# Constants ahead of x, x by tiles, and the first tile's projection weights through SBUF

### What is the reference?

```python
x = x + _L0_attn_ref(_layernorm(x, axis=-1), ...)   # phase A of the kernel
x = x + _L0_ffn_ref(_layernorm(x, axis=-1), ...)    # phase B
x = x + _L1_attn_ref(_layernorm(x, axis=-1), ...)   # phase C
x = x + _L1_ffn_ref(_layernorm(x, axis=-1), ...)    # phase D

def _mamba_fwd(x, norm_scale, w_in, conv_weight, conv_bias, A_log, dt_bias, w_out):
    residual = x
    xn = x * jax.lax.rsqrt(jnp.mean(x * x, axis=-1, keepdims=True) + EPS) * norm_scale
    proj = xn @ w_in                                 # gate, ssm_in, dt_raw, B, C
    conv = conv_bias + sum((conv_weight[k] * xp[:, k:k + T, :] for k in range(D_CONV)))
    h = jax.nn.silu(conv)
    ...                                              # scan over time with exp(A*dt), B, C
    y = y * jax.nn.silu(gate)
    return residual + y @ w_out
```

### What does the change do?

- The convolution weights `convT` come packed from the host as [128, 64] instead of [2048, 4], so that the transfer is one row per partition.
- The identity and the five constants are issued first on SyncE, then x in four transfers of one tile each: tiles 0 and 1 at once, tiles 2 and 3 after the first tile's weight stores. SyncE and GpSimd no longer wait for the start; ScalarE waits for the tile of x that it reads.
- For tile 0, GpSimd's queue casts each weight group from DRAM straight into the ring buffer in SBUF. SyncE stores it from there to the scratch; tiles 1 to 3 load from the scratch as before. A ring buffer is filled again when TensorE has multiplied with it and its store has landed. The loads are issued five ahead of everything, two after the residual additions, then two after each `halo` copy.
- The cast of the output weights `wo` is issued after the first tile's convolutions; the waits for `caus` and `sel` come later.
- The first group's matmul k waits for block k of the normalised x, no longer for all eight.

```diff
@@ a_sp @@
-    e.dma_start(b.scw[:].rearrange("p (c k) -> p c k", c=16),
-                d.convT.rearrange("(c p) k -> p c k", p=128)).then_inc(*g.initA.up())
+    e.dma_start(b.scw[:], d.convT).then_inc(*g.initA.up())
...
-    for i in range(NT):
+    x_load(e, g, 0)
+    x_load(e, g, 1)
+    for n in range(NGI):
+        e.wait_ge(*g.wic[n % NRI].at(n))
+        e.dma_start(d.wab[n], b.wi[n % NRI][:]).then_inc(*g.was[n % NRI].up(n))
+    x_load(e, g, 2)
+    x_load(e, g, 3)
+    for i in range(1, NT):
         for n in range(NGI):
             u = i * NGI + n
-            if i == 0 and n % 5 == 0:
-                e.wait_ge(*g.cast_a[n // 5].at("cast"))
+            if i == 1 and n < NRI:
+                for m in range(NGI - NRI, NGI):
+                    e.wait_ge(*g.was[m % NRI].at(m))
...
+def x_load(e, g, i):
+    e.dma_start(g.xr[:].rearrange("p (c t) -> p c t", c=KC)[:, :, i * TN:(i + 1) * TN],
+                g.x_in.rearrange("(c p) t -> p c t", p=128)[:, :, i * TN:(i + 1) * TN]).then_inc(*g.xin[i].up("x"))
@@ a_pool @@
+    a_p_load(e, g, range(NRI))
     e.dma_start(b.caus[:], d.caus).then_inc(*g.cast_m.up())
     e.dma_start(b.el[64:128, :], d.sel).then_inc(*g.cast_m.up("all"))
-    for n in range(7):
-        e.dma_start(d.wab[n * 5:(n + 1) * 5], d.wA[n * 5:(n + 1) * 5]).then_inc(*g.cast_a[n].up("cast"))
-    e.dma_start(d.wob, d.wo).then_inc(*g.cast_b.up("all"))
...
-    e.wait_ge(*g.cast_m.at("all"))
     a_p_res(e, g, 0, range(KC))
+    a_p_load(e, g, range(NRI, NRI + 2))
...
             e.tensor_copy(hal, raw[:, TN:TN + 3]).then_inc(*POOL.up("A", "halo", i, c))
+            if i == 0:
+                a_p_load(e, g, range(NRI + 2 + 2 * c, min(NGI, NRI + 4 + 2 * c)))
+            if i == 0 and c == 4:
+                e.wait_ge(*g.cast_m.at("all"))
...
+        if i == 0:
+            e.dma_start(d.wob, d.wo).then_inc(*g.cast_b.up("all"))
...
+def a_p_load(e, g, groups):
+    for n in groups:
+        if n >= NRI:
+            e.wait_ge(*g.PE.at("A", "in", 0, n - NRI))
+            e.wait_ge(*g.was[n % NRI].at(n - NRI))
+        e.dma_start(g.b.wi[n % NRI][:], g.dA.wA[n]).then_inc(*g.wic[n % NRI].up(n))
@@ a_pe @@
-            e.wait_ge(*g.wid[u % NRI].at(u))
-            if n == 0:
+            e.wait_ge(*(g.wid[u % NRI].at(u) if i else g.wic[n % NRI].at(n)))
+            if n == 0 and i:
                 e.wait_ge(*DVE.at("xn", "A", i, KC - 1))
...
             for k in range(KC):
+                if n == 0 and i == 0:
+                    e.wait_ge(*DVE.at("xn", "A", 0, k))
@@ sync, gpsimd @@
-            e.dma_start(g.xr[:].rearrange("p (c t) -> p c t", c=KC),
-                        g.x_in.rearrange("(c p) t -> p c t", p=128)).then_inc(*g.init0.up())
             e.dma_start(g.sid[:], g.identf).then_inc(*g.init0.up("all"))
-            start_wait(e, g)
...
-            start_wait(e, g)
```

More of the change, by code:

```diff
@@ L85, in ln_a_cast @@
     j = LN_ORDER.index((ph, i))
-    if c == 0 and ph != "A":
-        e.wait_ge(*g.DVE.at(*X_READY[ph, i]))
+    if c == 0:
+        e.wait_ge(*(g.xin[i].at("x") if ph == "A" else g.DVE.at(*X_READY[ph, i])))
     for sq in (0, 1):
@@ L244, in a_dram @@
     d.wA = nc.dram_tensor("A_wA", [NGI, 128, 1024], F32, kind="ExternalInput").ap()
-    d.convT = nc.dram_tensor("A_convT", [DI, 4], F32, kind="ExternalInput").ap()
+    d.convT = nc.dram_tensor("A_convT", [128, 64], F32, kind="ExternalInput").ap()
     d.cbT = nc.dram_tensor("A_cbT", [128, 16], F32, kind="ExternalInput").ap()
@@ L293, in a_sp @@
             e.dma_start(b.wi[u % NRI][:], d.wab[n]).then_inc(*g.wid[u % NRI].up(u))
-        if i > 0:
-            a_sp_wo(e, g, i - 1)
+        a_sp_wo(e, g, i - 1)
     a_sp_wo(e, g, NT - 1)
+def x_load(e, g, i):
+    e.dma_start(g.xr[:].rearrange("p (c t) -> p c t", c=KC)[:, :, i * TN:(i + 1) * TN],
+                g.x_in.rearrange("(c p) t -> p c t", p=128)[:, :, i * TN:(i + 1) * TN]).then_inc(*g.xin[i].up("x"))
 def a_sp_wo(e, g, i):
@@ L1722 @@
         ("cast_b", "cast_b", 16), ("cast_m", "cast_m", 16)]
-RINGS = [("wid", NRI), ("wod", 2), ("cast_a", 7), ("wsd", 4), ("wgd", NRD), ("cast_e", 6), ("cast_f", 6), ("cast_c", 5), ("fin", 8)]
+RINGS = [("wid", NRI), ("wod", 2), ("wic", NRI), ("was", NRI), ("xin", NT), ("wsd", 4), ("wgd", NRD), ("cast_e", 6), ("cast_f", 6), ("cast_c", 5), ("fin", 8)]
 def start_wait(e, g):
@@ L1751, in write_program @@
         g.cast_b, g.cast_m = (counts["cast_" + n] for n in "bm")
-        g.wid, g.wod, g.cast_a, g.wsd, g.wgd, g.cast_e, g.cast_f, g.cast_c, g.fin = ([counts[f"{n}{m}"] for m in range(size)] for n, size in RINGS)
+        g.wid, g.wod, g.wic, g.was, g.xin, g.wsd, g.wgd, g.cast_e, g.cast_f, g.cast_c, g.fin = ([counts[f"{n}{m}"] for m in range(size)] for n, size in RINGS)
         g.x_in = nc.dram_tensor("x_in", [D, T], F32, kind="ExternalInput").ap()
@@ L1873, in _prep_inputs @@
         A_wA=np.ascontiguousarray(wA),
-        A_convT=np.ascontiguousarray(np.asarray(inputs["L0_attn_conv_weight"], f32).T),
+        A_convT=np.ascontiguousarray(np.asarray(inputs["L0_attn_conv_weight"], f32).reshape(4, 16, 128).transpose(2, 1, 0)
+                                     .reshape(128, 64)),
         A_cbT=np.ascontiguousarray(np.asarray(inputs["L0_attn_conv_bias"], f32).reshape(16, 128).T),
```

### What does the profiler show before the change?

How to read it: one execution, slowest core, us unless ns; L and a number is a source line. 1 busy time by engine, 2 the same in 40 slices (tenths; PEclk the granted TensorE clock), 3 DMA queues, 4 the chain that set the end, 5 groups by cost and what they waited for, 6 DMA issues and landing times.

```text
span 2580.7 us, 31127 instructions; the slowest of 8 cores (2563.4 to 2580.7 us)
## 1 busy us (share of the span) xinstructions
PE 1969.0 (76%) x9235; PEld 854.0 (33%) x9235; DVE 1160.6 (45%) x1668; ACT 863.8 (33%) x1461; POOL 309.2 (12%) x338
## 2 busy tenths in 40 slices
PE   0037576587668887129899999998767899999999
PEld 0012232232223333004334444443323344444444
DVE  0044874864677873456663133344424523132311
ACT  0034344334434531546553342342333230303010
POOL 1022431440342440000000000000000000000000
PEclk9979679798879999559999999999989999999999
DMA  8962102112302313876432111692000282424241
GB/s 182 110 105 79 36 6 81 53 46 75 90 25 75 111 49 106 289 243 199 121 120 66 33 34 33 81 116 67 1 0 1 39 204 68 130 99 132 97 144 69
DMA packets 75441, 233.18 MB, mean 90 GB/s; under 512 B 10000, under 2 KB 10256, under 8 KB 73232
## 3 DMA queue, kind: packets, MB, share of 16 engines
q1 hardware_dynamic: 65504, 187.86, 23.6%
q0 software_dynamic: 9776, 43.32, 12.7%
HBM read 266.08 MB, written 34.34 MB: 116 GB/s over the span
## 4 chain that ended last, share of the span: by engine, by line
PE 61%; DVE 12%; ACT 7%; issue 7%; another core or an unknown queue 5%; DMA 5%; POOL 1%; DVEq 0%; ACTq 0%; SPq 0%; POOLq 0%
PE pB_pk L1218 8%; PE pB_pk L1196 7%; PE pA_pk L914 7%; PE pD_pk L1713 6%; PE pD_pk L1691 6%; PE pD_pk L1699 6%; PE pC_pk L1475 4%; PE pA_pk L760 3%; DMA pB_ws<-B_W 3%; PE pC_pk L1504 3%; PE pC_pk L1548 2%; ACT ln_xq L92 2%; DVE pA_cv L614 1%; DMA sid<-identf 1%
## 5 line engine op out<-in xcount | busy, mean ns | idle before, releaser
L914 PE MATMUL pA_pk<-ln_xn,pA_wi 128*128 128x512 bf16 x1120 | 269.1, 402 | 39.7 <-DMA pA_wi<-A_wab_scr 27.2
L1218 PE MATMUL pB_pk<-pB_hb,pB_w 128*128 128x512 bf16 x1024 | 230.2, 386 | 15.0 <-DVE xr L1159 12.4
L1196 PE MATMUL pB_pk<-ln_xn,pB_w 128*128 128x512 bf16 x1024 | 228.6, 381 | 3.9 <-DVE pB_w L1046 3.9
L1691 PE MATMUL pD_pk<-ln_xn,pD_ring 128*128 128x512 bf16 x768 | 181.4, 379 | 0.0
L1699 PE MATMUL pD_pk<-ln_xn,pD_ring 128*128 128x512 bf16 x768 | 181.4, 379 | 0.0
L372 POOL TENSOR_TENSOR pA_el<-pA_hl,pA_el 64x512 bf16<-64x512 bf16 x128 | 165.4, 1292 | 115.3 <-PE pA_pk L800 80.7
L1653 ACT ACTIVATE pD_sg<-pD_pk 128x512 bf16<-128x512 f32 x96 | 57.0, 597 | 360.6 <-PE pD_pk L1691 360.6
L1669 DVE TENSOR_TENSOR pD_hb<-pD_sg,pD_pk 128x512 bf16<-128x512 bf16 x96 | 65.9, 687 | 244.8 <-PE pD_pk L1699 156.3
L104 PE MATMUL pA_pk<-ln_xq,ln_ones 128*128 128x512 bf16 x64 | 26.1, 415 | 196.1 <-ACT ln_xq L92 191.7
L914 PEld LDWEIGHTS pA_pk<-ln_xn,pA_wi 128*128 128x128 bf16 x1120 | 113.0, 103 | 187.3 <-issue 73.4
L1713 PE MATMUL pD_pk<-pD_hb,pD_wd 128*128 128x512 bf16 x768 | 166.4, 379 | 0.0
(11 more groups left out here) (187 smaller groups left out, 2716.8 us busy)
## 6 DMA issues: line engine op xcount, KB each, us to landing
pB_ws<-B_W SPq DMA_DIRECT2D x128, 512.0 KB, 4.7
pD_ring<-D_wgu_scr SPq DMA_DIRECT2D x96, 512.0 KB, 3.8
pA_wi<-A_wab_scr SPq DMA_DIRECT2D x140, 256.0 KB, 2.6
pA_wo<-A_wob_scr SPq DMA_DIRECT2D x32, 512.0 KB, 3.8
D_wgu_scr<-D_wgu POOLq DMA_DIRECT2D x6, 2048.0 KB, 87.2
A_wab_scr<-A_wA POOLq DMA_DIRECT2D x7, 1280.0 KB, 60.9
xr<-x_in SPq DMA_DIRECT2D x1, 8192.0 KB, 28.8
x_out<-xr SPq DMA_DIRECT2D x8, 1024.0 KB, 6.4
```

The costliest lines, as they stand in the source:

```text
L914: mm = e.matmul(b.pI[n % 3][:], b.wi[u % NRI][:, k * 128:(k + 1) * 128], g.XN[i % 2][:, k * TN:(k + 1) * TN], start=(k == 0), stop=(k == K ...
L1196: mm = e.matmul(b.pU[(f % 2) * 2 + t][:], b_w8(b, b_place(0, fc), k), xn(g, i, k), start=(k == 0), stop=(k == KC - 1))
L1218: mm = e.matmul(b.pD[t][:], b_w8(b, b_place(1, fc), dm), b_h(b, t, f), start=(f == 0), stop=(f == 7))
L1691: mm = e.matmul(b.pG[fc % 2][:], b.ring[u % NRD][:, k * 128:(k + 1) * 128], xn(g, i, k), start=(k == 0), stop=(k == KC - 1))
```

### How fast was the old version?

| what | value |
|---|---|
| median of 3 runs | 2581.48 us (2579.96 to 2583.36) |
| the profiled execution's own time | 2582.22 us |
| its span, slowest core (core 7) | 2580.7 us (cores 2563.4 to 2580.7) |
| busy: PE, DVE, ACT, POOL | 76%, 45%, 33%, 12% |
| 0 to 31.5 us | PE busy 0.00 us, DMA share 0.86, 268 GB/s |
| 31.5 to 131.5 us | PE busy 0.00 us, DMA share 0.98, 108 GB/s |
| 131.5 to 169 us | PE busy 6.88 us of 37.5 |
| 169 to 246 us | PE busy 56.58 us of 77, granted clock 0.88, DMA share 0.27 |
| 246 to 292 us | DVE busy 39.20 us of 46, PE 20.68 us |

### What was predicted before the run?

The prediction took the start as the bound, one wait for the last constant queued behind large cast packets. It summed 2581.5 - 112 (earlier first matmuls) + 5 (late first-tile weights) to about 2474 us, between 2456 and 2502.

### Faster or slower?

The kernel now needs 3.9% less time.

The kernel after takes 0.9613 of the time before (95% interval 0.9593 to 0.9632). From 2581.57 us (median of 4 runs) that is 2481.7 us, 99.9 us less. The profiled execution took 2487.30 us; its slowest core is core 0 with a span of 2485.5 us (cores 2460.0 to 2485.5).

The account below looks back on a forecast made before the run.

Parts of the forecast that it names:

- one wait holds the start: Before TensorE's first weight group at 169.19 us: a 100.04 us wait for the last constant, landing 92.7 us after issue.
- the smaller x: At the start: asking for 2 MB of x instead of 8 MB, which took 28.8 us.
- its 22 us for x's first tile: At the start: x's first tile stands after an estimated 22 us, where 131.55 us passed before.
- 17 us for the casts ahead of it: At the start: five first groups, 1.3 MB, and 0.6 MB of masks take 17 us at 111 GB/s.
- 7 us for x: At the start: x's tile takes 7 us at the pace of before.
- 34.6 us from x's first tile to the first matmuls: Before the first matmul: the 37.6 us stay, less about 3 us for the hidden table load and block-by-block normalisation.
- the 112 us forecast: At the start: the first matmuls come some 112 us earlier.
- lose 5 us of the gain: First tile: weights asked for after the halo copy mostly arrive in time; late ones take 5 us off the gain.
- way to a slower kernel: First tile: casts into SBUF at 30 us a pair starve the ring of five; about 2790 us, chance of slower 0.02.

### Why was the prediction right in its time and wrong in a step?

It forecast 2474 us (2456 to 2502); the measured ratio gives 2481.7 us.

**What bounds the start.** The prediction said that one wait holds the start, the one for the last constant, and that this constant queued behind cast packets of 15 KB. The queueing was right. The step that failed is that this wait alone is the bound. The cause is the packet size of the DRAM-to-DRAM casts on GpSimd's queue against everything on SyncE's queue: constants, x and weight loads. The two queues moved 728 and 702 packets between 40 and 160 us before, with 13.33 MB and 0.26 MB. With the constants alone ahead of x, the kernel took 1.0013 of the time (1.0000 to 1.0027), because the weight loads then crawled instead: groups of weights came 24 and then 38 us apart. On core 7 before, the two waits even ended together: its first matmul, at 169.19 us, was released by the first weight load, 1.2 us behind the last block of the normalised x. With only the rows of the scratches in DRAM set apart, which cut the casts' packets to 2 KB, it took 0.9782 (0.9765 to 0.9798), 56 of the 100 us. The Trainium skill, "DMA: Bandwidth & Descriptors", section "Queues, rings and completion order", states that each DMA engine takes turns between the queues it has work for, a packet at a time; by that rule each of SyncE's packets waits out one cast packet. The traces agree, in what the profile counts as packets: 291 against 294 with the constants alone ahead, 660 against 665 with the first tile's weights cast DRAM to DRAM in the kernel after, and 32 against 34 with the output weights' cast at its start. The change took away the wait for weights too. The prediction had not seen that wait, so the part of its time that rests on it came out right by luck.

**Which parts carry the gain.** The prediction named the constants, the smaller x and the casts by rows of 2 KB. It did not name the moved cast of the output weights, though its 22 us for x's first tile have only five weight groups and the masks ahead of x, which holds only with that cast moved. Undone alone from the kernel after, the move costs 31 to 40 us (2518.49 and 2518.99 us, against 2478.74 to 2487.30 us), since x's first tile then lands at 65.8 us instead of 27.3. The cast straight into SBUF, undone alone, costs some 70 us (2551.65 us): its packets are 2 KB rows, and the weights need no trip through the scratch; how the 70 us divide between these two was not measured. The two costs are not a sum, as both delay the same start. Nor was it measured what x by tiles and the packed convolution weights are worth by themselves.

**When x's first tile stands.** The prediction had x's first tile in SBUF at 22 us, though its two terms, 17 us for the casts ahead of it and 7 us for x, add up to 24; measured was 27.30 us. Left out were the constants, to which it gave no time. They go ahead of x on SyncE's queue, 128 packets each, and take turns with cast packets. DMA view of the kernel after, core 0, 5 to 15 us:

```profile
q0 software_dynamic: 690, 1.20, 85.9%
q1 hardware_dynamic: 701, 0.28, 14.9%
```

Of SyncE's 701 packets most were the constants, the last of which landed at 16.2 us. x's first tile followed 11 us later. How much of the missing time is theirs was not measured apart.

**From there to the first group.** The prediction expected 34.6 us from x's first tile to the first matmuls. To the first group's last matmul it was 62.53 - 27.30 = 35.2 us, and ScalarE read the first group's result at 63.60 us where it was 172.97 us before: 109.4 us earlier, of the 112 us forecast.

**What the first tile gives back.** The prediction expected to lose 5 us of the gain to weights that come late in the first tile. None was lost: 137.8 us on core 0 from the first group's result to the scan's first scaling, against 138.5 us on core 7 before. TensorE's 10.5 us of waits for weights did not lengthen it. That they fell where VectorE sets the pace is likely, as the chain runs over VectorE's convolutions in the second half of the tile, but it was not tested.

**From 110 us at the scan to 100 us at the end.** On core 7 before and core 0 after, the scan's first scaling moved from 311.49 to 201.40 us. Core 7 was the last core to start before; the others started up to 38 us earlier and were then held by the weights (core 6 waited 19.83 us between its first two groups). As the mean of the eight cores, the scan's first scaling came at 306.5 us before and 202.5 us after, 104 us earlier, and the spans ended at 2573.9 and 2471.5 us, 102.4 us apart. With the casts' packets alone cut to 2 KB these two means were 241.4 and 2512.7 us. The slowest core after, core 0, loses its time behind the scan's start, at a lower granted clock. Windows view of the kernel after, 270 to 918 us, of core 0 and then of core 3 (PE, PEld, DVE, ACT and POOL busy, granted clock, DMA share, GB/s):

```profile
270.00:918.00 648.00, 503.24 (x2528) 212.04 (x2526) 418.22 (x585) 257.12 (x483) 205.23 (x219) 0.86 0.23 67
...
270.00:918.00 648.00, 483.13 (x2528) 206.78 (x2526) 425.51 (x594) 263.12 (x495) 201.27 (x219) 0.89 0.25 74
```

For the same 2528 matmuls core 0's TensorE is busy 20 us longer at 0.86 than core 3's at 0.89. Core 0 multiplies first in phase B at 1052.0 us, core 3 at 1032.9 us. This belongs to that execution: the three other runs that count ended at 2478.74 to 2481.09 us. Why the granted clock differs between cores was not settled.

**The way to a slower kernel.** The prediction's way to a slower kernel, which it held unlikely, was a cast into SBUF so slow that the ring of weight buffers runs empty, at 30 us for a pair. A cast took 4.8 us from issue to landing (median of 35), so this didn't occur.

### What carries over to other kernels?

Where a small transfer on one queue lands late while another queue casts, count the packets of both in that stretch: if the counts are equal and the bytes are not, the size of the other queue's packets sets your latency. To be first in its own queue then does not help a transfer (the last constant landed at 90.6 us, though issued at 3.4 us); to be issued before the casts does (4.3 us), but what stands behind it in the queue still waits. Cut those packets (rows into SBUF, or a destination whose rows don't join), or issue the large casts only when nothing urgent is in flight. And look at all cores: here the slowest core's chain named the constants, while a core that had them 37 us earlier waited for the weights next.

### What did the runs show of the hardware that was not expected?

- A DRAM-to-DRAM cast whose rows lie end to end in the destination goes in large packets: 928 for 13.96 MB, about 16 KB of output each in the projection weights' casts (203 packets for 3.28 MB, 60 to 90 us on core 7 before) and 32 KB in the output weights' (32 packets for 1.05 MB). Rows set 2112 bytes apart made 6880 packets of the same bytes, and the casts' share of the engines hardly moved (31.3% to 30.3% of 400 us).
- With x's first tile loading beside the output weights' cast, packets of 2 KB on SyncE's queue took turns with packets of 32 KB on GpSimd's: 34 packets, 0.07 MB, in 10 us, and 917 packets, 1.85 MB, in the 6 us from 60 us on, behind the cast.
- The same 0.5 KB constant, last of five, took 92.7 us from issue to landing beside packets of 16 KB, 23.6 us beside 2 KB packets from DRAM to DRAM, 12.7 us in the kernel after, and 4.3 us when it was issued before the casts. Issued ahead of x but while the casts of 16 KB packets ran, it took 87.1 us.
